# Weighted values of 16-head attention written by column strips of the TensorE array

## The chip, the cores and the metric

The kernel runs on one core of a Trainium2 chip. The metric is the time of one execution on the device, in microseconds. Beside the timed runs there is one execution under the hardware profiler, from which all rows below are taken.

## The reference

One gated cross-attention layer with a mixture of experts behind it, all in float32. There are 64 batches of 128 rows and 128 features, and a context of 77 rows with 64 features for each batch.

```
qh = (layernorm(x) @ Wq + bq)    # 16 heads of 8
kh = (ctx @ Wk + bk);  vh = (ctx @ Wv + bv)
attn = softmax(qh kh^T / sqrt(8))              # 128 x 77 a head
x = x + tanh(g_xattn) * ((attn vh) @ Wo + bo)
...
x = x + tanh(g_ffn) * experts(layernorm(x))    # best 2 of 8
```

## The kernel before

**Stages.** Constants are made and the first loads come in. Then comes the attention, one batch (a unit) a step. Behind it the rows are sorted by expert and written to DRAM, 72 tiles of 256 rows go through the experts, and the results are gathered and added.

**Steps of the attention stage.** Every engine runs its own program, written out by hand, and engines meet at semaphores. `steps` calls one function for each step k; a step works on several units at once, each at another point of its way: scores and maxima of unit k-1, weighted values and normalisation of unit k-2, the output projection of unit k-3, the gate logits of unit k-5, the query projection of unit k. Four units share one piece of context work (`quad`), done in four phases over four steps: transposes of the context (L1021), keys (L1027), values of rows 0 to 63 (L1031), values of rows 64 to 76 (L1038). All these matmuls and the projections L1072, L1074 and L1078 write one PSUM bank, `misc_ps`, so the next step's context work waits until VectorE has read the last projection (L709, L716, L722).

**The order on TensorE in a step** is: the context phase; `scores` (L965, 12 matmuls on four tiles of 32 rows); `turn_weights` of the second half of the heads (L987, L991, L992); `weighted(0)`; three transposes (L1056 to L1061); `less_maxima(0)` (L977); `weighted(1)`; the projections; `less_maxima(1)`; the transpose of the sums back (L1086); `turn_weights` of the next unit's first half.

**The weighted values.** The 16 heads are worked as two halves (x = 0, 1) of eight. `p` holds the exponentials of one half, 8 x 64 columns for the context rows 0 to 63 and 8 x 13 columns for the other rows. Transposed (`pt`), the first part makes four chunks of 128 partitions, each a pair of heads; the rest is a fifth chunk of 104 partitions. `weighted(x)` multiplies the five chunks with `v_rest` and `v_pairs` and adds them up in 128 partitions of `av_ps`: 64 partitions of values of the eight heads and 64 with their sums of exponentials, which come from columns of ones. In `v_pairs` each head has a block of 128 columns, almost all zeros, and the window of 128 columns that a chunk takes slides over them, so that the pair lands at its place:

```
first = x * CH * 128 + c * (128 - 2 * DK)
last = nc.tensor.matmul(sums, pairs[:, first:first + 128], ...,
                        start=False, stop=(c == CH - 1))
```

ScalarE copies the sums to `oT` (L567), TensorE transposes them back (L1086), and VectorE takes reciprocals (L728) and multiplies (L731) into `cc`.

**Other lines that the prediction speaks of.** L550 and L675 put the values of rows 0 to 63 into `v_pairs`, L680 the masked values of the other rows into `v_rest`. VectorE's order in a step is: maxima of the scores (L653), context phase, copy of transposed weights (L661), moments (L690, L694, L700), second maxima, L705, L709, L716, L722, L728, L731, and the statistics L740 and L746. GpSimd takes the power L430 between L700 and L705. ScalarE's L571 makes the high part of the queries, which L709 takes from the whole. In the constants VectorE zeroes `km`, `v_pairs` (L632), `v_rest` (L633) and a PSUM bank, and writes the columns of ones (L637, L638, L644); TensorE's first wait is for the last of them. The late stages use the memory of `v_pairs` under the name `late`.

## Time and profile before

| | |
|---|---|
| time, median of 3 runs | 971.14 us (969.33 to 971.93) |
| profiled execution | 969.2 us, span from first to last instruction 967.5 us |
| busy share of the span | TensorE 72%, its weight loads 67%, VectorE 67%, ScalarE 41%, GpSimd 52% |
| granted clock of TensorE, mean of the span | 0.87 |

PE is TensorE's matmuls, PEld its weight loads, DVE is VectorE, ACT ScalarE, POOL GpSimd. L1007 is line 1007 of the kernel. Matmuls are pipelined: one lasts longer in the record than the step from one start to the next, and their ends are modelled, so starts are the surer numbers. Neighbouring instructions of a line are merged into one row with their count; a row of a timeline begins with its start and its length. One multiplication of two f32 operands appears as two weight loads and two matmuls.

### The profile page before, as it was taken

The page shows a single profiled execution, that of the slowest core. Times are in us where ns is not written, and L with a number is a line of the kernel's source. Part 1 is how long each engine was busy: PE and PEld are TensorE (multiplying, and loading weights), DVE is VectorE, ACT ScalarE, POOL GpSimd, SP SyncE. Part 2 cuts the span into 40 slices and gives each one's busy share as a digit, 9 for nine tenths or more (in the row PEclk, how much of TensorE's full clock was granted, in tenths as well). Part 3 has the DMA queues.
Part 4 walks back from the last instruction along what each step waited for, and adds up shares of the span by engine and source line. Part 5 has one row for each costly group of instructions (what it writes and reads, how often), then busy time and mean ns, then how long its engine had stood idle before and what let it go on. Part 6 is the DMA issues. An engine that isn't in the chain of part 4 may idle for free.

```text
span 967.5 us, 21927 instructions
## 1 busy us (share of the span) xinstructions
PE 693.3 (72%) x6162; PEld 647.6 (67%) x6162; DVE 647.5 (67%) x1944; ACT 392.0 (41%) x997; POOL 502.6 (52%) x626
## 2 busy tenths in 40 slices
PE   2799999999999999999300000002999999999900
PEld 1689899898989889898200000002999999999900
DVE  5788888888888888887662222225667666666658
ACT  1355555555555555555300000001555555555500
POOL 0555454555455454555127777774555555555510
PEclk9999999999999999999655555555999999999965
DMA  2000111110101166100001111111222222222269
GB/s 64 26 5 27 37 59 36 58 36 34 57 31 30 36 209 142 34 2 2 0 12 54 52 52 52 52 52 47 71 76 77 78 76 76 76 76 76 66 226 309
DMA packets 71586, 62.44 MB, mean 65 GB/s; under 512 B 16514, under 2 KB 65156, under 8 KB 71556
## 3 DMA queue, kind: packets, MB, share of 16 engines
q1 hardware_dynamic: 43680, 30.20, 10.8%
q0 software_dynamic: 8704, 17.91, 5.6%
q10 hardware_dynamic: 19172, 13.98, 4.6%
q8 instruction: 14, 0.23, 0.1%
q14 instruction: 16, 0.13, 0.0%
HBM read 30.46 MB, written 31.60 MB: 64 GB/s over the span
## 4 chain that ended last, share of the span: by engine, by line
PE 71%; issue 10%; POOL 8%; DVE 6%; DMA 2%; DVEq 1%; ACT 1%; POOLq 0%; SPq 0%
PE pair_ps L1132 13%; PE av_ps L1007 12%; POOL routed L476 8%; PE pair_ps L987 5%; PE s_ps L965 4%; PE s_ps L977 4%; PE s_ps L1122 4%; PE s_ps L1121 4%; PE s_ps L1123 4%; PE av_ps L1003 3%; PE misc_ps L1031 2%; PE misc_ps L1038 2%; PE misc_ps L1108 2%; PE misc_ps L1072 2%; PE misc_ps L1074 1%
## 5 line engine op out<-in xcount | busy, mean ns | idle before, releaser
L488 POOL DMA_INDIRECT expert_out<-v_pairs,row_now x144 | 142.2, 987 | 116.6 <-DVE v_pairs L901 93.6
L476 POOL DMA_INDIRECT routed<-v_pairs,slot_now x128 | 126.0, 984 | 68.4 <-issue 36.6
L1108 PE MATMUL misc_ps<-ident,v_pairs 128*128 128x128 f32 x144 | 28.3, 279 | 183.4 <-DMA v_pairs<-routed 182.4
L430 POOL TENSOR_TENSOR rstd<-var_eps,half_power 128x2 f32 (+1 forms) x69 | 48.3, 700 | 201.7 <-DVE var_eps L700 201.7
L613 ACT ACTIVATE v_pairs<-s_ps,v_pairs 128x256 f32<-128x256 f32 x288 | 112.8, 474 | 75.3 <-PE s_ps L1123 75.3
L1108 PEld LDWEIGHTS misc_ps<-ident,v_pairs 128*128 128x128 f32 x144 | 18.3, 144 | 184.7 <-issue 184.7
L1132 PE MATMUL pair_ps<-v_pairs 128*128 128x128 f32 x1152 | 140.1, 275 | 0.0
L1007 PE MATMUL av_ps<-pt,v_pairs 128*128 128x128 f32 x1024 | 135.2, 275 | 0.0
L1132 PEld LDWEIGHTS pair_ps<-v_pairs 128*128 128x128 f32 x1152 | 134.8, 192 | 0.1
L1007 PEld LDWEIGHTS av_ps<-pt,v_pairs 128*128 128x128 f32 x1024 | 124.5, 191 | 0.0
L653 DVE TENSOR_REDUCE mx<-s_ps 128x8 fp32r<-128x616 f32 x128 | 102.2, 798 | 25.3 <-PE s_ps L965 23.3
L604 ACT ACTIVATE xgT<-misc_ps 128x256 fp32r<-128x256 f32 x72 | 27.6, 383 | 222.8 <-PE misc_ps L1108 222.8
L845 DVE TENSOR_SCALAR v_pairs<-xs,rstd,shift 128x256 f32 (+1 forms) x64 | 26.6, 415 | 118.4 <-DMA routed<-v_pairs,slot_now 118.3
L1121 PE MATMUL s_ps<-xgT,w_now 128*128 128x256 f32 x288 | 88.1, 306 | 0.0
L532 ACT ACTIVATE pt<-pair_ps 128x384 f32<-128x384 f32 x128 | 63.3, 494 | 60.5 <-PE pair_ps L987 58.6
L705 DVE SCALAR_TENSOR_TENSOR shift<-moments,rstd 128x2 f32 (+1 forms) x69 | 69.3, 1004 | 22.7 <-POOL rstd L430 22.7
L1122 PE MATMUL s_ps<-xgT,w_low_now 128*128 128x256 f32 x288 | 82.0, 285 | 0.0
L1123 PE MATMUL s_ps<-xgT_low,w_now 128*128 128x256 f32 x288 | 81.9, 284 | 0.0
L438 POOL TENSOR_TENSOR km<-kst,headmask 128x616 fp32r<-128x616 f32 x64 | 78.0, 1218 | 0.0
L524 ACT ACTIVATE p<-s_ps 128x512 f32<-128x512 f32 x128 | 76.2, 595 | 0.7 <-PE s_ps L977 0.7
L560 ACT ACTIVATE tT<-misc_ps 128x384 f32<-128x384 f32 (+2 forms) x69 | 32.2, 467 | 87.2 <-PE misc_ps L1061 79.8
L987 PE MATMUL pair_ps<-ident,p 128*128 128x128 f32 x384 | 66.8, 283 | 0.5 <-ACT pt L532 0.5
(153 smaller groups left out, 1700.4 us busy)
## 6 DMA issues: line engine op xcount, KB each, us to landing
routed<-empty ACTq DMA_DIRECT2D x12, 774.0 KB, 4.6
v_pairs<-routed SPq DMA_DIRECT2D x72, 129.0 KB, 2.1
v_pairs<-expert_out SPq DMA_DIRECT2D x16, 512.0 KB, 5.7
xs<-in_x SPq DMA_DIRECT2D x8, 512.0 KB, 3.8
arena<-in_L_ffn_W SPq DMA_DIRECT2D x2, 2048.0 KB, 10.9
out_x<-xs ACTq DMA_DIRECT2D x16, 256.0 KB, 5.9
expert_out<-v_pairs,row_now POOLq DMA_INDIRECT x144
arena<-in_L_ffn_W SPq DMA_DIRECT2D x4, 512.0 KB, 6.6
```

Source lines behind the costliest of these rows:

```text
L438: nc.gpsimd.tensor_tensor(km[:, u % 2, :, :, 0:KV], kst[:, place_, :, j * KV:(j + 1) * KV].bitcast(F32).unsqueeze(2).broadcast_to([128, 2, ...
L476: nc.gpsimd.indirect_dma_start(out=routed, out_offset=bass.IndirectOffsetOnAxis(ap=slot_now[:, u, c:c + 1], axis=0), in_=nrow[:, u, c, :], ...
L488: nc.gpsimd.indirect_dma_start(out=expert_out, out_offset=bass.IndirectOffsetOnAxis(ap=row_now[:, u, s_:s_ + 1], axis=0), in_=yb[:, u, s_, ...
L524: nc.scalar.activation(p[:, x, 0:HALF * HI].rearrange("q (t r k) -> q t r k", t=2, k=HI), scores[:, :, :, 0:HI], ACT.Exp, scale=SCALE)
L613: nc.scalar.activation(hT[:, v, c, :], st_ps[:, v, c // 2, (c % 2) * TILE:(c % 2 + 1) * TILE], ACT.Gelu_apprx_tanh, bias=wbuf[:, v, O_B1 + ...
L653: nc.vector.tensor_reduce(mx[:, x, :], s_ps[:, 2 * x:2 * x + 2, 0:CH * LK].rearrange("q t (r k) -> q t r k", k=LK)[:, :, :, 0:KV], AX.X, A ...
L987: last = nc.tensor.transpose(pair_ps[:, 0, c * T:(c + 1) * T], p[:, x, c * T:(c + 1) * T], ident[:, :])
L1007: last = nc.tensor.matmul(sums, pairs[:, first:first + 128], pt[:, x, c * T:(c + 1) * T], start=False, stop=(c == CH - 1))
L1121: nc.tensor.matmul(dst, high, xgT[:, v, :], start=True, stop=False)
L1122: nc.tensor.matmul(dst, low, xgT[:, v, :], start=False, stop=False)
L1123: last = nc.tensor.matmul(dst, high, xgT_low[:, v, :], start=False, stop=True)
L1132: last = nc.tensor.matmul(pair_ps[:, u, s_ * D:(s_ + 1) * D], hT[:, u, c, s_ * 128:(s_ + 1) * 128], wbuf[:, u, O_W2 + c * D:O_W2 + (c + 1) ...
```

## The change

The result of a half is laid out otherwise. The 128 partitions of `av_ps` are four groups of 32 (`CT`), one for each pair of heads: 16 partitions of values and 16 of sums. The fifth chunk still writes all 128 partitions first, with a full-width `v_rest` in the new order. Then each of the four paired chunks is multiplied with 32 columns of `v_pairs` and adds into its own 32 partitions only, which makes it a matmul on one 32-column strip of the array. `v_pairs` has 32 columns a head instead of 128 and becomes a part of `late`, which is now a tensor of its own. The mask `restmask` is written out to 64 columns, and the views of `rden`, `av_ps` and `cc` follow the new order.

```diff
--- before.py
+++ after.py
@@ -34,8 +34,9 @@
     HALF = HEADS // 2
     RK = KV - HI
     RR = HALF * RK
-    HVALS = HALF * DK
     CH = 4
+    PAIR = 2 * DK
+    CT = 2 * PAIR
     SCALE = float(1.0 / (DK ** 0.5))
 
     E, _, F = W1.shape
@@ -73,7 +74,7 @@
         neg_ident = sb("neg_ident", [128, 128], F32R)
         head16 = sb("head16", [128, HEADS])
         headmask = sb("headmask", [128, CH])
-        restmask = sb("restmask", [RR, HALF])
+        restmask = sb("restmask", [RR, HALF * DK])
         wq = sb("wq", [D, D])
         bq_col = sb("bq_col", [D, 1])
         wk = sb("wk", [DC + 1, D])
@@ -93,14 +94,13 @@
         ctx_rest = sb("ctx_rest", [DC + 1, CB, RR])
         kst = sb("kst", [128, 2, 2, CB * KV], F32R)
         km = sb("km", [128, 2, 2, CH, LK], F32R)
-        v_pairs = sb("v_pairs", [128, 2, CB, HALF, 128])
         v_rest = sb("v_rest", [RR, 2, CB, 2, 128])
         qst = sb("qst", [D, 2, 2, T], F32R)
         mx = sb("mx", [T, 2, HALF], F32R)
         p = sb("p", [T, 2, HALF * KV])
         pt = sb("pt", [128, 2, (CH + 1) * T])
         oT = sb("oT", [128, 2 * T])
-        rden = sb("rden", [T, 2, HALF])
+        rden = sb("rden", [T, HALF, 2])
         cc = sb("cc", [T, 2, D])
         tT = sb("tT", [128, 3 * T])
         stats1 = sb("stats1", [T, 6])
@@ -155,10 +155,11 @@
                 return view.rearrange("p (a b) -> p a b", b=dims[1])
             return view.rearrange("p (a b c) -> p a b c", b=dims[1], c=dims[2])
 
-        late = v_pairs[:, :, :, :, :].rearrange("p u b j c -> p (u b j c)")
         O_XG = max(2 * BUNDLE + 2 * FC * TILE, PICKS * RB * 2 * D)
         O_YB = O_XG + 2 * SUB * (D + 1)
         O_NROW = O_YB + 2 * SUB * D
+        late = sb("late", [128, O_NROW + ROWS_DEEP * 2 * (D + 1)])
+        v_pairs = late[:, 0:2 * CB * HALF * CT].rearrange("p (u b j c) -> p u b j c", u=2, b=CB, j=HALF)
         wbuf = part(late, 0, 2, BUNDLE)
         hT = part(late, 2 * BUNDLE, 2, FC, TILE)
         picked = part(late, 0, PICKS, RB, 2 * D)
@@ -399,9 +400,9 @@
                                          base=DK - 1, pattern=[[DK, HEADS]], channel_multiplier=-1))
             make(nc.gpsimd.memset(restmask[:, :], 1.0))
             make(nc.gpsimd.affine_select(out=restmask[:, :], in_=restmask[:, :], compare_op=ALU.is_ge, fill=0.0,
-                                         base=0, pattern=[[-RK, HALF]], channel_multiplier=1))
+                                         base=0, pattern=[[-RK, HALF], [0, DK]], channel_multiplier=1))
             make(nc.gpsimd.affine_select(out=restmask[:, :], in_=restmask[:, :], compare_op=ALU.is_ge, fill=0.0,
-                                         base=RK - 1, pattern=[[RK, HALF]], channel_multiplier=-1))
+                                         base=RK - 1, pattern=[[RK, HALF], [0, DK]], channel_multiplier=-1))
 
             def routing_consts(k):
                 if k == 0:
@@ -633,17 +634,18 @@
             nc.vector.memset(v_rest[:, :, :, :, :], 0.0).then_inc(masks_made, 1)
             nc.vector.memset(pair_ps[:, 1, :], 0.0).then_inc(masks_made, 1)
             dve.wait_ge(masks_made, 5)
-            pairs = v_pairs[:, :, :, :, :].rearrange("p u b j c -> p (u b j) c")
-            nc.vector.memset(pairs[0:HI, :, HVALS:HVALS + DK], 1.0).then_inc(masks_made, 1)
-            nc.vector.memset(pairs[HI:128, :, HVALS + DK:HVALS + 2 * DK], 1.0).then_inc(masks_made, 1)
+            pairs = v_pairs.rearrange("p u b j c -> p (u b j) c")
+            nc.vector.memset(pairs[0:HI, :, PAIR:PAIR + DK], 1.0).then_inc(masks_made, 1)
+            nc.vector.memset(pairs[HI:128, :, PAIR + DK:CT], 1.0).then_inc(masks_made, 1)
             dve.wait_ge(const_made, 5)
             nc.vector.tensor_reduce(headmask[:, :], head16[:, :].rearrange("p (t r) -> p r t", r=CH),
                                     AX.X, ALU.add).then_inc(masks_made, 1)
             dve.wait_ge(const_made, 8)
             dve.wait_ge(masks_made, 6)
             nc.vector.tensor_copy(
-                v_rest[:, :, :, :, HVALS:128].rearrange("p u b x (h d) -> p (u b x) h d", d=DK),
-                restmask[:, :].unsqueeze(1).unsqueeze(3).broadcast_to([RR, 2 * CB * 2, HALF, DK])).then_inc(masks_made, 1)
+                v_rest[:, :, :, :, :].rearrange("p u b x (c s d) -> p (u b x) c s d", s=2, d=PAIR)[:, :, :, 1],
+                restmask[:, :].rearrange("p (c d) -> p c d", d=PAIR).unsqueeze(1).broadcast_to(
+                    [RR, 2 * CB * 2, CH, PAIR])).then_inc(masks_made, 1)
 
             def step(k, u, turn):
                 def maxima(x):
@@ -678,10 +680,10 @@
                     if phase == 3:
                         dve.wait_ge(v_rest_ps, c + 1)
                         nc.vector.tensor_tensor(
-                            v_rest[:, buf, :, :, 0:HVALS].rearrange("p b x (h d) -> p (b x) h d", d=DK),
-                            misc_ps[0:RR, :].rearrange("p (a h c) -> p a h c", h=HALF, c=DK),
-                            restmask[:, :].unsqueeze(1).unsqueeze(3).broadcast_to([RR, 2 * CB, HALF, DK]),
-                            ALU.mult).then_inc(v_rest_done, 1)
+                            v_rest[:, buf].rearrange("p b x (c s d) -> p (b x) c s d", s=2, d=PAIR)[:, :, :, 0],
+                            misc_ps[0:RR, :].rearrange("p (a c d) -> p a c d", c=CH, d=PAIR),
+                            restmask[:, :].rearrange("p (c d) -> p c d", d=PAIR).unsqueeze(1).broadcast_to(
+                                [RR, 2 * CB, CH, PAIR]), ALU.mult).then_inc(v_rest_done, 1)
                 if has(k, 2):
                     turned(k - 2, 1)
                 if has(k, -1):
@@ -723,14 +725,14 @@
                                             ALU.add).then_inc(logit_done, 1)
                 if has(k, 2):
                     b = k - 2
-                    back = av_ps[:, 2 * T:4 * T].rearrange("p (x s h d) -> p x s h d", x=2, s=2, d=DK)
+                    back = av_ps[:, 2 * T:4 * T].rearrange("p (j s h d) -> p j s h d", j=HALF, s=2, d=DK)
                     dve.wait_ge(back_ps, b + 1)
                     nc.vector.reciprocal(rden[:, :, :], back[:, :, 1, :, 0]).then_inc(rden_done, 1)
                     dve.wait_ge(rden_done, b + 1)
                     at(dve, turn_ps, k)
                     nc.vector.tensor_tensor(
-                        cc[:, u % 2, :].rearrange("p (x h d) -> p x h d", x=2, d=DK), back[:, :, 0],
-                        rden[:, :, :].unsqueeze(3).broadcast_to([T, 2, HALF, DK]), ALU.mult).then_inc(cc_done, 1)
+                        cc[:, u % 2, :].rearrange("p (j h d) -> p j h d", j=HALF, d=DK), back[:, :, 0],
+                        rden[:, :, :].unsqueeze(3).broadcast_to([T, HALF, 2, DK]), ALU.mult).then_inc(cc_done, 1)
                 if has(k, -2):
                     if u == XB - 2:
                         dve.wait_ge(x_in, turn * 16 + 32)
@@ -998,14 +1000,12 @@
                         at(pe, cc_done, b)
                     pe.wait_ge(ptA_sb, 2 * b + (x + 1))
                     pe.wait_ge(ptB_sb, 2 * b + (x + 1))
-                    sums = av_ps[:, x * T:(x + 1) * T]
-                    pairs = v_pairs[:, buf, j].rearrange("p j c -> p (j c)")
-                    nc.tensor.matmul(sums, v_rest[:, buf, j, x, :], pt[0:RR, x, 4 * T:5 * T], start=True, stop=False)
+                    nc.tensor.matmul(av_ps[:, x * T:(x + 1) * T], v_rest[:, buf, j, x, :], pt[0:RR, x, 4 * T:5 * T],
+                                     start=True, stop=False, skip_group_check=True)
                     for c in range(CH):
-
-                        first = x * CH * 128 + c * (128 - 2 * DK)
-                        last = nc.tensor.matmul(sums, pairs[:, first:first + 128], pt[:, x, c * T:(c + 1) * T],
-                                                start=False, stop=(c == CH - 1))
+                        last = nc.tensor.matmul(av_ps[c * CT:(c + 1) * CT, x * T:(x + 1) * T],
+                                                v_pairs[:, buf, j, x * CH + c, :], pt[:, x, c * T:(c + 1) * T],
+                                                start=False, stop=True, skip_group_check=True)
                     last.then_inc(av_done, 1)
 
                 if has_quad(k):
```

## Rows read from the trace of the kernel before

**Rows 1.** The page: the chain that ended last, by engine and line.
```profile
PE 71%; issue 10%; POOL 8%; DVE 6%; DMA 2%; DVEq 1%; ACT 1%; POOLq 0%; SPq 0%
PE pair_ps L1132 13%; PE av_ps L1007 12%; POOL routed L476 8%; PE pair_ps L987 5%; PE s_ps L965 4%; PE s_ps L977 4%; PE s_ps L1122 4%; PE s_ps L1121 4%; PE s_ps L1123 4%; PE av_ps L1003 3%; PE misc_ps L1031 2%; PE misc_ps L1038 2%; PE misc_ps L1108 2%; PE misc_ps L1072 2%; PE misc_ps L1074 1%
```
**Rows 2.** Busy time of each engine by stage, us and instructions.
```profile
core 0: us, PE busy (x) PEld busy (x) DVE busy (x) ACT busy (x) POOL busy (x), PEclk, DMA share, GB/s
...
39.00:464.00 425.00, 421.96 (x3905) 383.38 (x3904) 350.46 (x1008) 237.26 (x610) 221.02 (x319) 1.00 0.16 48
```
**Rows 3.** Timeline of TensorE in one step, start and length in us.
```profile
255.55 0.39 PE L1003 MATMUL av_ps<-pt,v_rest 104*128 104x128 f32 x2
...
257.28 0.39 PE L1003 MATMUL av_ps<-pt,v_rest 104*128 104x128 f32 x2
257.50 1.06 PE L1007 MATMUL av_ps<-pt,v_pairs 128*128 128x128 f32 x8
258.39 0.39 PE L1072 MATMUL misc_ps<-tT,wq 128*128 128x128 f32 x2
```
**Rows 4.** Timeline of VectorE: L705 and L709 over five steps.
```profile
245.72 0.35 DVE L709 SCALAR_TENSOR_TENSOR qst<-misc_ps,bq_col,qst 128x128 fp32r<-128x128 f32 x1 [0.67 <-ACT qst L571]
...
251.29 1.03 DVE L705 SCALAR_TENSOR_TENSOR shift<-moments,rstd 128x2 f32 x1 [0.32 <-POOL rstd L430]
252.47 0.35 DVE L709 SCALAR_TENSOR_TENSOR qst<-misc_ps,bq_col,qst 128x128 fp32r<-128x128 f32 x1
...
272.99 0.35 DVE L709 SCALAR_TENSOR_TENSOR qst<-misc_ps,bq_col,qst 128x128 fp32r<-128x128 f32 x1 [0.67 <-ACT qst L571]
```
**Rows 5.** Waits of VectorE, 50 to 460 us: total, times, longest.
```profile
DVE qst L709 <- ACT qst L571: 14.9, 27, 1.0
```
**Rows 6.** TensorE's groups by shape, whole span: busy us, mean ns.
```profile
L1007 PE MATMUL av_ps<-pt,v_pairs 128*128 128x128 f32 x1024 | 135.2, 275 | 0.0
...
L1007 PEld LDWEIGHTS av_ps<-pt,v_pairs 128*128 128x128 f32 x1024 | 124.5, 191 | 0.0
...
L965 PEld LDWEIGHTS s_ps<-km,qst 32*128 32x128 f32 x768 | 29.1, 185 | 13.7 <-issue 8.6
```
**Rows 7.** Timeline of TensorE around the scores, read in short windows.
```profile
254.10 0.28 PE L1031 MATMUL misc_ps<-wv,ctx_pairs 65*128 65x128 f32 x1
254.31 0.41 PE L965 MATMUL s_ps<-km,qst 32*128 32x312 f32 x4
...
254.56 0.46 PE L965 MATMUL s_ps<-km,qst 32*128 32x312 f32 x8
...
254.70 0.31 PE L965 MATMUL s_ps<-km,qst 32*128 32x312 f32 x3
...
254.94 0.44 PE L987 MATMUL pair_ps<-ident,p 128*128 128x128 f32 x2
```
**Rows 8.** Timeline of the constants, several engines.
```profile
3.99 6.88 DVE L632 MEMSET v_pairs<- 128x8192 f32 x1 [1.66 <-issue]
11.25 1.76 DVE L633 MEMSET v_rest<- 104x2048 f32 x1 [0.38 <-issue]
...
15.74 0.75 PE L1021 MATMUL misc_ps<-ident,ctx_rows 77*65 77x77 f32 x4 [15.74 <-DVE v_rest L644]
...
1.26 0.28 POOL L393 TENSOR_SCALAR_AFFINE_SELECT ident<-ident 128x128 f32<-128x128 f32 x1 [0.24 <-POOL ident L392]
...
2.74 0.19 POOL L403 TENSOR_SCALAR_AFFINE_SELECT restmask<-restmask 104x8 f32<-104x8 f32 x1
...
2.63 0.46 ACTq L498 DMA_DIRECT2D wv<-in_L_xattn_bv  x1
...
6.89 1.28 ACT L540 ACT_TABLE_LOAD   x1 [6.89 <-issue]
```
**Rows 9.** VectorE's groups in four steps, 240.0 to 267.2 us: mean ns.
```profile
L680 DVE TENSOR_TENSOR v_rest<-misc_ps,restmask 104x512 f32<-104x512 f32 x1 | 0.7, 681 | 0.0
...
L755 DVE COPY ctx_pairs<-ctxT 65x512 f32<-65x512 f32 x1 | 0.4, 414 | 0.0
```

## The prediction

> **What bounds the kernel now.** I read the page's shares and its chain first [rows 1]: TensorE carries 71% of the chain, and the two largest pieces are the expert multiplication L1132 and the one that the change rewrites, L1007. The stage table [rows 2] then says where L1007 can matter: in the attention stage, 39 to 464 us, TensorE is busy 421.96 of 425.00 us at a granted clock of 1.00 (the 2.4 GHz level), with VectorE at 350.46. The stages behind it hold no instruction that the change touches, so they keep their time.
>
> Inside the stage I read one step of the TensorE queue [rows 3]. The weighted values come twice: after 255.55 and after 257.28. Eight starts of L1007 (two for each f32 multiplication) lie between 257.50 and the next line's start at 258.39: 0.89 us, 0.11 us a start. I call this 0.89 W. TensorE goes from line to line without a pause, so whatever is added to W lengthens each of the 64 steps by twice that.
>
> What is taken from W is another matter. Four steps make a cycle, as one phase of the context work is done in each. VectorE's L709 shows its length [rows 4]: from 245.72 to 272.99, 27.27 us. L709 needs ScalarE's L571, which needs TensorE's projection behind both W; but it also stands behind L705, which waits for GpSimd's L430. In three of the four steps L705 ends 0.13 to 0.15 us before L709 starts (252.32 and 252.47 in the rows; two more such pairs lie between them and 272.99). Only the fourth has slack: 0.67 us. And nothing in the way from L709 by L722, the next step's matmuls on the same PSUM bank, the scores, the maxima and L430 back to L705 passes through a W. So a shorter W can give about 0.67 + 3 x 0.13 = 1.06 us a cycle, 16 cycles: 17 us. The waits of VectorE [rows 5] say nearly the same by themselves: L709 waited for L571 14.9 us in total between 50 and 460 us. I take 14.9 us as the most that the stage can give, however short W becomes. Losses have no such cap.
>
> **The change, part by part.** *The strips.* The count stays: 1024 starts of L1007 [rows 6], but each loads 32 columns instead of 128, and the four chunks are four different tiles of the array. The trace has no column strip. The nearest rows are the scores, which use four tiles of 32 rows [rows 6, 7]. At 254.31 four of them start together, four more at 254.56, the last at 254.70: tiles do run side by side, and a second use of a tile waits for the first. They also show what it costs to change the shape of the tile: the last full-array start of L1031 is at 254.10, so the first score comes 0.21 us later where 0.11 is the usual step (+0.10); the second wave comes 0.25 later where the third comes 0.14 later (+0.11, the loads standing open); the next full-array line L987 comes 0.24 after the last wave where 0.14 would do (+0.10); its second start lies at about 254.94 + 0.44 - 0.28 = 255.10, 0.16 later instead of 0.11 (+0.05). One round trip is 0.36 us. Now there is one such trip a step, for the scores; the change adds two, one around each W.
>
> The Trainium skill, TensorEngine Tiling (Array Packing), section Key Properties, speaks against the change here: a change of tiling mode, not of the tile, drains TensorE. The trace agrees, with these 0.36 us; without a drain the 5 steps below would be 0.55 us and the stage at its cap.
>
> Next, how far the strips overlap. The instructions of one chunk stand next to each other, two for each multiplication, both on the same strip; the scores change tile at each instruction. If starts stay in order, the second half of a chunk waits 0.11 us for the first, and then the next chunk's first half can start beside it: 5 steps instead of 8. W then is 0.36 + 5 x 0.11 = 0.91 us against 0.89. The open load (0.11) was seen on loads of 128 columns and 185 ns [rows 6]; for 32 columns I take half, an estimate, which makes W 0.85: 0.04 us less each, 0.08 a step, less than the slack of every step. Over 64 steps: 5.1 us gained. Bounds: two steps only (all first halves side by side, then all second ones), 0.36 + 0.22 = 0.58 us, a gain of 0.31 that VectorE caps; and no overlap, 0.36 + 8 x 0.11 = 1.24 us, a loss of 0.35. I stay near 5 steps because in-order starts that wait only for their own tile are what the three waves show.
>
> The Trainium skill, TensorE: Matmul & The Clock Gate, Part 3, gives 2.38 times for three column tiles. By that W would be 0.89 / 2.38 + 0.36 = 0.73 us, an estimate, and the time about 955 us. No run here has shown column tiles.
>
> *The first multiplication L1003* keeps its size and its two starts; it stays a full-array one, so the change of shape falls between it and the strips. *The zeroing of v_pairs* shrinks from 8192 to 2048 columns. It takes 6.88 us [rows 8] and stands on the path: VectorE goes through its constants in order, and the first TensorE instruction waits until 15.74 us for L644, the last of them. The zeroing of v_rest, 2048 columns, takes 1.76 us in the same list. So 5.1 us go. Nothing else holds the start at 10.6 us, as far as rows show: GpSimd's masks end at 2.93 us, the last of the four weight loads that TensorE needs first is issued by 3.09, and ScalarE's table load ends at 8.17 [rows 8]. If the gap of 0.38 us ahead of L633 (nothing visible is waited for) grew with the shift, 4 us would be left; I take 5.1.
>
> *Edits costed at nothing.* The mask restmask gets 64 columns instead of 8: GpSimd's L401 and L403 take 0.19 each, its select over 128 columns 0.28 [rows 8], so at most 0.3 us more in a queue that ends 7 us before anyone needs it. L550, L675, L728, L731 and L680 [rows 9] move as many elements as before in runs of 8 or 16. L680 could gain from a mask without a repeated element; its bound is the 0.41 us of the copy L755 of as many elements [rows 9], 0.27 less in one step of four, 4 us in all. Were it slower by as much, the cycle would pay the same 4 us, as L680 stands between the maxima and L661 in VectorE's queue. I take zero. The separate tensor for the late stage moves no work.
>
> **The sum.** The profiled execution took 969.2 us, span 967.5, so 1.7 us lie around it. 969.2 - 5.1 (zeroing) - 5.1 (strips) = 959.0 us. The median of the runs, 971.1, lies 1.9 us (0.2%) above that execution, so the forecast for a median is 961 us, and the rivals are counted from 971.1 too.
>
> **The rivals.** *Strips do not overlap enough (slower).* The strips share all rows, unlike the scores' tiles, and each of 6 to 8 steps is paid in turn. W is 0.36 + 0.66 to 0.88 = 1.02 to 1.24, 0.13 to 0.35 more, times 128: 17 to 45 us lost, 5 gained: 983 to 1011 us. It decides from W = 0.89 + 5.1 / 128 = 0.93 us on, as there the zeroing is eaten up. For it: only row tiles are seen to overlap. Against it: full-array starts, which all share their rows, have loads of 191 ns hidden in a step of 0.11 [rows 3, 6], so a load under way holds nobody up. The Trainium skill, TensorE: Matmul & The Clock Gate, Part 3, says that a load overlaps matmuls in flight only where the row group differs; by that the strips' loads would stand open and this rival would hold. The full-array loads of this trace do not bear that out.
>
> *Strips overlap fully.* Two or three steps, W 0.58 to 0.69; VectorE becomes the bound with the cap of 14.9 us: 971.1 - 5.1 - 14.9 = 951 us. For it: the first wave of the scores, four at once. Against it: the order of halves in a chunk.
>
> *No tile at all.* The 32 columns run as a narrow use of the whole array: no drain, no overlap, W 0.89 as before, 966 us from the zeroing alone.
>
> **How the numbers follow.** In-order overlap as summed: 0.46, its own range 957 to 969 (W from 0.91 to 0.81; at 0.08 less, three steps give 0.13 and one 0.16, 8.8 us). Not enough overlap: 0.30. Full overlap: 0.16. No tile: 0.08. Runs of this kernel lie within 0.3% of one another, so I call 0.3%, 2.9 us, the bound of no change. Faster: 0.62 (0.40 of the first, all of the third, 0.06 of the last). Same: 0.06. Slower: 0.32. The range goes from 949, just below full overlap, to 992, which takes in the first third of the slower case and leaves out 0.2.
>
> **What would show it.** The first TensorE instruction at about 10.6 us instead of 15.74. In a step, the second start of a chunk about 0.11 us behind its first, the next chunk's first within a few hundredths of that second one, and 0.85 us from the first strip to the line behind the strips, seen best at the second W of a step. L709 in the three tight steps still right behind L705 or waiting less; the 14.9 us of waits down to about 10. Four steps in 26.95 us. If the cycle is longer than 27.27, the strips queue up; if it is near 26.3 with L709 never waiting, they overlap fully. The prediction is wrong above all if the change of shape costs another amount around column strips than around row tiles, or if the granted clock in this stage falls below 1.00.

## Result and the profile after

The changed kernel takes 940.82 us (median of 4 runs, 940.5 to 942.33) against 971.07 us (4 runs, 969.33 to 971.93): a ratio of 0.9694, 95% interval 0.9677 to 0.9711. The forecast was 961 us in a range of 949 to 992, so the time lies below the range. The sign was right, the size was not: 30.25 us came where 10 were expected. The profiled execution took 940.99 us, span 939.2, which is 28.3 us less than the span of before.

The page's chain, its shares by engine and its costliest lines, answers to [rows 1]:

```profile
PE 40%; DVE 21%; issue 20%; POOL 12%; DMA 3%; DVEq 2%; POOLq 1%; ACT 1%; SPq 0%
PE pair_ps L1132 14%; POOL routed L477 7%; DVE shift L707 5%; POOL rstd L431 4%; PE s_ps L1121 4%; PE s_ps L1123 4%; PE s_ps L1122 4%; PE s_ps L967 4%; DVE pt L663 2%; PE misc_ps L1031 2%; PE misc_ps L1038 2%; DMA routed<-late,slot_now 2%; PE misc_ps L1108 2%; DVE xs L929 2%; DVE var_eps L702 1%
```

The weighted values, 12% of the chain before, are no longer among its costliest lines, and TensorE fell from 71% to 40%. VectorE (L707, L663) and GpSimd's L431 have come in. The expert multiplication L1132 is as before.

The stage table, attention only, answers to [rows 2]:

```profile
33.00:440.00 407.00, 379.07 (x3919) 296.65 (x3917) 351.09 (x1018) 231.56 (x612) 223.01 (x322) 1.00 0.17 50
```

TensorE is busy 379.07 us where it was 421.96, and now stands idle for 28 of 407 us; VectorE has the same 351 us. The granted clock is 1.00 in both, so it explains nothing.

TensorE's timeline of one half, with a narrower window of the same place, answers to [rows 3]:

```profile
241.82 0.39 PE L1003 MATMUL av_ps<-pt,v_rest 104*128 104x128 f32 x2
242.14 0.42 PE L1006 MATMUL av_ps<-pt,late 128*32 128x128 f32 x8
242.50 0.49 PE L1072 MATMUL misc_ps<-tT,wq 128*128 128x128 f32 x2
242.82 0.39 PE L1074 MATMUL misc_ps<-wo,tT 128*128 128x128 f32 x2
...
241.94 0.27 PE L1003 MATMUL av_ps<-pt,v_rest 104*128 104x128 f32 x1
242.14 0.32 PE L1006 MATMUL av_ps<-pt,late 128*32 128x128 f32 x4
...
242.27 0.29 PE L1006 MATMUL av_ps<-pt,late 128*32 128x128 f32 x4
```

Four of the eight starts come together at 242.14, the other four 0.13 us later at 242.27: two steps, not five. From the first to the line behind them (L1072) it is 0.36 us against 0.89; every second half between 60 and 400 us shows the same. The price of the change of shape lies around this: the first strip comes 0.20 us after the last full-array start (241.94 to 242.14, where 0.11 is usual), and L1074 comes 0.32 us behind L1072 where it took 0.23. So I compare the whole stretch, L1003 to L1074: 1.34 us before (257.28 to 258.62), 1.00 now. In the sense of the prediction's W, which had the change of shape in it, W is 0.89 - 0.34 = 0.55 us.

Where the 28.3 us of the span lie is read from three places. First, the start; TensorE's first instruction and VectorE's constants, answering to [rows 8]:

```profile
2.71 1.76 DVE L633 MEMSET late<- 128x2048 f32 x1 [0.38 <-issue]
4.85 1.76 DVE L634 MEMSET v_rest<- 104x2048 f32 x1 [0.38 <-issue]
...
9.34 0.75 PE L1021 MATMUL misc_ps<-ident,ctx_rows 77*65 77x77 f32 x4 [9.34 <-DVE v_rest L645]
```

It starts at 9.34 instead of 15.74: 6.4 us. Second, the 64 queries of the stage. L709 of before (L711 after), each by source line, with its first and last start:

```profile
L709 DVE SCALAR_TENSOR_TENSOR qst<-misc_ps,bq_col,qst x64: 339/351/352, 29.6 to 454.2; 128x128 fp32r<-128x128 f32 x64
```

```profile
L711 DVE SCALAR_TENSOR_TENSOR qst<-misc_ps,bq_col,qst x64: 336/339/351, 23.2 to 427.8; 128x128 fp32r<-128x128 f32 x64
```

From first to last it was 424.6 us and is 404.6: 20.0 us. VectorE's timeline of a step of after answers to [rows 4]; L711 hardly waits for ScalarE any more (0.3 us in total between 50 and 430 us), and it starts by its record before L707 has ended:

```profile
249.73 1.05 DVE L707 SCALAR_TENSOR_TENSOR shift<-moments,rstd 128x2 f32 x1 [0.30 <-POOL rstd L431]
250.70 0.34 DVE L711 SCALAR_TENSOR_TENSOR qst<-misc_ps,bq_col,qst 128x128 fp32r<-128x128 f32 x1
```

Third, the steps behind the last of them, up to the router's count (L1101, 486.3 before and 458.2 now): 32.1 and 30.4 us, 1.7 less. What is left, 0.2 us, lies behind. The medians differ by 1.9 us more: the profiled execution of before lay 1.7 us below its median, that of after 0.2 above.

### The profile page after: what moved, and what is told of

It reads as the page before. It is cut to its first block, busy times and chain, and to the rows that moved or that the text cites. A ratio compares the mean times of both kernels' runs of the same rounds, so it can differ in the third digit from the quotient of the medians.

```text
span 939.2 us, 21927 instructions
## 1 busy us (share of the span) xinstructions
PE 648.6 (69%) x6162; PEld 559.6 (60%) x6162; DVE 640.9 (68%) x1944; ACT 385.7 (41%) x997; POOL 503.7 (54%) x626
## 4 chain that ended last, share of the span: by engine, by line
PE 40%; DVE 21%; issue 20%; POOL 12%; DMA 3%; DVEq 2%; POOLq 1%; ACT 1%; SPq 0%
PE pair_ps L1132 14%; POOL routed L477 7%; DVE shift L707 5%; POOL rstd L431 4%; PE s_ps L1121 4%; PE s_ps L1123 4%; PE s_ps L1122 4%; PE s_ps L967 4%; DVE pt L663 2%; PE misc_ps L1031 2%; PE misc_ps L1038 2%; DMA routed<-late,slot_now 2%; PE misc_ps L1108 2%; DVE xs L929 2%; DVE var_eps L702 1%
## 5 line engine op out<-in xcount | busy, mean ns | idle before, releaser
L489 POOL DMA_INDIRECT expert_out<-late,row_now x144 | 142.1, 987 | 116.8 <-DVE late L903 93.9
L477 POOL DMA_INDIRECT routed<-late,slot_now x128 | 126.0, 985 | 68.4 <-issue 35.7
L1108 PE MATMUL misc_ps<-ident,late 128*128 128x128 f32 x144 | 28.2, 279 | 183.5 <-DMA late<-routed 182.4
L614 ACT ACTIVATE late<-s_ps,late 128x256 f32<-128x256 f32 x288 | 112.9, 475 | 75.3 <-PE s_ps L1123 75.3
L431 POOL TENSOR_TENSOR rstd<-var_eps,half_power 128x2 f32 (+1 forms) x69 | 48.3, 700 | 172.5 <-DVE var_eps L702 172.5
L1132 PE MATMUL pair_ps<-late 128*128 128x128 f32 x1152 | 140.1, 275 | 0.0
L1132 PEld LDWEIGHTS pair_ps<-late 128*128 128x128 f32 x1152 | 134.8, 192 | 0.2
L1108 PEld LDWEIGHTS misc_ps<-ident,late 128*128 128x128 f32 x144 | 18.3, 145 | 184.8 <-issue 184.7
L847 DVE TENSOR_SCALAR late<-xs,rstd,shift 128x256 f32 (+1 forms) x64 | 26.5, 415 | 118.1 <-DMA routed<-late,slot_now 118.0
L707 DVE SCALAR_TENSOR_TENSOR shift<-moments,rstd 128x2 f32 (+1 forms) x69 | 69.4, 1005 | 22.7 <-POOL rstd L431 22.7
L890 DVE CAST w_now<-arena 128x512 fp32r x72 | 36.7, 510 | 44.4 <-PE s_ps L1123 26.0
L979 PE MATMUL s_ps<-mx,neg_ident 128*128 128x312 f32 x256 | 66.2, 341 | 0.0
```

The lines of the kernel that those rows point to most:

```text
L431: nc.gpsimd.tensor_tensor(rstd[:, k + 1, :], var_eps[:, :], half_power[:, :], ALU.pow).then_inc(rstd_done, 1)
L477: nc.gpsimd.indirect_dma_start(out=routed, out_offset=bass.IndirectOffsetOnAxis(ap=slot_now[:, u, c:c + 1], axis=0), in_=nrow[:, u, c, :], ...
L489: nc.gpsimd.indirect_dma_start(out=expert_out, out_offset=bass.IndirectOffsetOnAxis(ap=row_now[:, u, s_:s_ + 1], axis=0), in_=yb[:, u, s_, ...
L614: nc.scalar.activation(hT[:, v, c, :], st_ps[:, v, c // 2, (c % 2) * TILE:(c % 2 + 1) * TILE], ACT.Gelu_apprx_tanh, bias=wbuf[:, v, O_B1 + ...
L707: nc.vector.scalar_tensor_tensor(out=shift[:, k + 1, :], in0=moments[:, :, 0], scalar=-1.0, in1=rstd[:, k + 1, :], op0=ALU.mult, op1=ALU.m ...
L1132: last = nc.tensor.matmul(pair_ps[:, u, s_ * D:(s_ + 1) * D], hT[:, u, c, s_ * 128:(s_ + 1) * 128], wbuf[:, u, O_W2 + c * D:O_W2 + (c + 1) ...
```

## The experiments

All times stand beside runs of the kernel before on the same chip (medians 970.37 and 970.46 us; 971.76 for the one run beside uneven_strips). Ratios and intervals are against these.

**zero_wide**: the strips as they are, the zeroing as wide as before.

```diff
-        late = sb("late", [128, O_NROW + ROWS_DEEP * 2 * (D + 1)])
+        late = sb("late", [128, 8192])
-            nc.vector.memset(v_pairs[:, :, :, :, :], 0.0).then_inc(masks_made, 1)
+            nc.vector.memset(late[:, 0:8192], 0.0).then_inc(masks_made, 1)
```

> The changed kernel, but zeroing 8192 columns of late in the constants, as the kernel before did, where 2048 are needed. Theory (the saving is the zeroing of 2048 columns for 8192, 5.1 us, and 1.3 us of gap ahead of it): the first TensorE instruction goes back from 9.3 to about 15.7 us, the attention stage is as long as in the changed kernel, 947.2 us. Rival (the gap ahead of the zeroing has to do with where it stands, not with its width): 945.9 us. Rival (the start is hidden behind loads): 940.8 us.

Measured: 947.54 us (4 runs), ratio 0.9759 (0.9735 to 0.9782). TensorE starts at 15.74 again, and L711 runs from 29.6 to 434.1, 404.5 us as with the small zeroing. So the start is worth 6.7 us by the medians, 6.4 by the trace, and it adds to the stage without touching it. VectorE's row:

```profile
3.99 6.88 DVE L633 MEMSET late<- 128x8192 f32 x1 [1.66 <-issue]
```

**zero_half**: half of that width, one run.

```diff
-        late = sb("late", [128, O_NROW + ROWS_DEEP * 2 * (D + 1)])
+        late = sb("late", [128, 8192])
-            nc.vector.memset(v_pairs[:, :, :, :, :], 0.0).then_inc(masks_made, 1)
+            nc.vector.memset(late[:, 0:4096], 0.0).then_inc(masks_made, 1)
```

> The changed kernel, zeroing 4096 columns of late in the constants. It tells what the gap ahead of the zeroing goes by, 0.38 us for 2048 columns and 1.66 us for 8192. By width: between the two, about 0.8 us. By a step between the widths: 0.38 or 1.66 us. The zeroing itself 3.5 us, 942 to 944 us in all.

Measured: 945.03 us (one run). The time of one run says little here; VectorE's row and TensorE's start at 11.47 us decide:

```profile
3.14 3.47 DVE L633 MEMSET late<- 128x4096 f32 x1 [0.80 <-issue]
```

The idle time ahead of a zeroing, which the profile gives no releaser for, is 0.38, 0.80 and 1.66 us ahead of 2048, 4096 and 8192 columns. It goes with the width, about a fifth of the instruction's own 1.76, 3.47 and 6.88 us. That is the part of the 6.4 us that the forecast of 5.1 missed: 1.66 - 0.38 = 1.28 us.

**two_strips and one_strip**: the same eight starts on two strips, or all on one. The sums of several pairs of heads then fall into the same partitions; the number and the size of the instructions stay.

The edit of two_strips, then that of one_strip:

```diff
-                        last = nc.tensor.matmul(av_ps[c * CT:(c + 1) * CT, x * T:(x + 1) * T],
+                        last = nc.tensor.matmul(av_ps[(c % 2) * CT:(c % 2 + 1) * CT, x * T:(x + 1) * T],
```

```diff
-                        last = nc.tensor.matmul(av_ps[c * CT:(c + 1) * CT, x * T:(x + 1) * T],
+                        last = nc.tensor.matmul(av_ps[0:CT, x * T:(x + 1) * T],
```

> The changed kernel, but the four chunks use only two strips (chunks 0 and 2 the first, 1 and 3 the second), so the sums are put together wrongly. Theory A (each strip has its own order, and a half waits only for what stands ahead of it on its own strip): starts come in four pairs, about 0.11 us from pair to pair, and the stretch from the first strip to the line behind the second half's weighted values grows from 0.35 to about 0.57 us; of 0.44 us more a step VectorE hides about 0.2, so about 955 us. Theory B (starts keep the order of the program): single starts at both ends and pairs between, five steps, about 0.68 us, about 965 us. Rival (the gain of the strips was that 32 columns are cheaper, not that strips run side by side): 941 us.

> The changed kernel, but all four chunks use the first strip, so the sums are put together wrongly. No strips side by side are left, only the change of the array's shape and the narrow loads. Theory (the gain is strips side by side): eight starts 0.11 us apart, 1.0 us or more from the first strip to the line behind, longer than the 0.89 before as two changes of shape a step come on top: 985 to 1000 us, slower than the kernel before. Rival (32 columns are cheaper in themselves): 0.35 us as in the changed kernel and 941 us.

Measured: two_strips 949.63 us (2 runs), ratio 0.9779 (0.9748 to 0.9809); one_strip 998.76 us (2 runs), ratio 1.0285 (1.0252 to 1.0317). TensorE's timeline of one half, two_strips first, one_strip behind:

```profile
244.88 0.39 PE L1003 MATMUL av_ps<-pt,v_rest 104*128 104x128 f32 x2
245.19 0.63 PE L1006 MATMUL av_ps<-pt,late 128*32 128x128 f32 x8
245.75 0.49 PE L1072 MATMUL misc_ps<-tT,wq 128*128 128x128 f32 x2
246.08 0.39 PE L1074 MATMUL misc_ps<-wo,tT 128*128 128x128 f32 x2
```

```profile
247.96 0.39 PE L1003 MATMUL av_ps<-pt,v_rest 104*128 104x128 f32 x2
248.28 1.06 PE L1006 MATMUL av_ps<-pt,late 128*32 128x128 f32 x8
249.27 0.49 PE L1072 MATMUL misc_ps<-tT,wq 128*128 128x128 f32 x2
```

On two strips the starts come in four pairs, 0.56 us to L1072; on one strip they come singly, 0.99 us. So a strip takes a start every 0.11 us or so, and different strips side by side. One strip gives the prediction's slower rival: the stretch L1003 to L1074 is 1.64 us against 1.34, all of it the change of shape, 0.30 us a half, and the kernel is 28 us slower. The surprise was the time of two_strips, 949.6 where 955 stood: TensorE needs more time there than in the changed kernel, and the stage paid for a third of it only (the numbers are in the table below).

**uneven_strips**: does a start pass others that wait? One chunk on strip 1, the other three on strip 0; one run.

```diff
-                        last = nc.tensor.matmul(av_ps[c * CT:(c + 1) * CT, x * T:(x + 1) * T],
+                        g = 1 if c == 1 else 0
+                        last = nc.tensor.matmul(av_ps[g * CT:(g + 1) * CT, x * T:(x + 1) * T],
```

> The changed kernel, but chunk 1 alone uses the second strip, and chunks 0, 2 and 3 the first, so the sums are put together wrongly. The four starts together and four 0.13 us later of the changed kernel fit two orders, and so do the four pairs on two strips. Theory A (each strip takes its own instructions as they come, and a start passes others that wait for another strip): two starts together at the beginning (chunks 0 and 1), two together 0.13 us later (their second halves), then four single ones, six steps, about 0.78 us. Theory C (all first halves are started in the order of the chunks, then all second halves): a pair, two single starts, a pair, two single starts, also six steps. Theory B (the order of the program, both halves of a chunk next to each other): first start single, then a pair, seven steps, about 0.89 us. Time 964 to 975 us.

Measured: 972.18 us (one run, beside 971.76). TensorE's timeline of one half, read in windows that end at 249.40, 249.50 and 249.58 us, and in one that holds the last start alone (the count is of the starts so far, the length runs to the end of the last of them):

```profile
249.33 0.30 PE L1007 MATMUL av_ps<-pt,late 128*32 128x128 f32 x2
...
249.33 0.41 PE L1007 MATMUL av_ps<-pt,late 128*32 128x128 f32 x4
...
249.33 0.52 PE L1007 MATMUL av_ps<-pt,late 128*32 128x128 f32 x5
...
249.90 0.27 PE L1007 MATMUL av_ps<-pt,late 128*32 128x128 f32 x1
...
250.10 0.49 PE L1073 MATMUL misc_ps<-tT,wq 128*128 128x128 f32 x2
```

Two starts by 249.40, four by 249.50, five by 249.58: a pair, a pair, and then four single starts 0.11 us apart, the last at 249.90. The rows don't name the strip of a start; that a pair is on two strips follows from one_strip, where a strip takes one start at a time. If each multiplication had to make both its starts before the next one began, the first start would stand alone, since the second needs the same strip; if all first halves went ahead of all second ones, single starts would follow the first pair. So the waiting second half of chunk 0 does not hold up chunk 1 on the other strip. The Trainium skill, TensorE: Matmul & The Clock Gate, Part 3, says that matmuls start and end strictly in the order of the program. Whether these rows break that rule stays open: they do if the halves are matmuls of their own that stand in the queue chunk by chunk, as the prediction took it, but they do not if each multiplication counts as one, or if the halves stand there already interleaved, and no row shows the queue. That tiles work independently, as TensorEngine Tiling (Array Packing), Key Properties, has it in the Trainium skill, the rows bear out.

**km_early**: GpSimd makes its wide product `km` at the head of its step, ahead of `rstd`, so that VectorE's L707 no longer runs beside it (L707 had 1039 ns for 128x2 elements).

The block that moves is GpSimd's, whole with its waits:

```diff
             def step(k, u, turn):
-                if has_norm(k):
-                    pool.wait_ge(var_done, k + 2)
...
-                    nc.gpsimd.tensor_tensor(rstd[:, k + 1, :], var_eps[:, :], half_power[:, :],
-                                            ALU.pow).then_inc(rstd_done, 1)
                 if has(k, 0):
                     place_, j = half_of(u, 0)
...
                         ALU.mult).then_inc(km_done, 1)
+                if has_norm(k):
+                    pool.wait_ge(var_done, k + 2)
...
+                    nc.gpsimd.tensor_tensor(rstd[:, k + 1, :], var_eps[:, :], half_power[:, :],
+                                            ALU.pow).then_inc(rstd_done, 1)
```

> The changed kernel, but GpSimd makes km at the head of its step instead of between the power and the scaling. The wide GpSimd multiplication that makes km (1.2 us) now runs while VectorE works on shift (L707, 1.04 us, but 0.17 in the constants where GpSimd is idle). Theory (VectorE's chain is the bound of the changed kernel, and L707 is stretched by GpSimd's work beside it): shift falls to about 0.2 us, VectorE waits at L711 for ScalarE again, and the step shortens by 0.15 to 0.25 us, where TensorE takes over: 925 to 931 us. Rival (the stretch moves to another VectorE instruction): 941 us, another row longer by as much. Rival (L707 is long by itself): 941 us and L707 still at 1.04.

Measured: 940.24 us (4 runs), ratio 0.9683 (0.9659 to 0.9708), no different from the change alone. VectorE's groups of L707, after first, km_early behind (count, busy us and mean ns, idle):

```profile
L707 DVE SCALAR_TENSOR_TENSOR shift<-moments,rstd 128x2 f32 x48 | 49.9, 1039 | 15.0 <-POOL rstd L431 15.0
```

```profile
L707 DVE SCALAR_TENSOR_TENSOR shift<-moments,rstd 128x2 f32 x48 | 7.7, 161 | 15.0 <-POOL rstd L442 15.0
```

The suspected cost was real: L707 falls from 1039 to 161 ns. But L711 then waits 44.4 us for ScalarE (0.3 in after), so the time saved on L707 became a wait. The theory that L707 alone bounds the new kernel falls. Its rival, that the stretch moves to another instruction, holds at least in part: the copy L757 takes 870 ns where it took 604 in after.

**context_first**: VectorE's context copy of the step (L672, L677 or L682) goes ahead of the first maxima.

```diff
-                if has(k, 1):
-                    maxima(0)
                 if has_quad(k):
                     c, _, phase = quad(k, u, turn)
...
                                 [RR, 2 * CB, CH, PAIR]), ALU.mult).then_inc(v_rest_done, 1)
+                if has(k, 1):
+                    maxima(0)
```

The reason was in the waits of TensorE and VectorE of the changed kernel, 50 to 430 us (total, times, longest):

```profile
PE misc_ps L1056 <- DVE kst L672: 8.3, 14, 0.7
PE misc_ps L1056 <- DVE v_rest L682: 5.0, 14, 0.4
PE misc_ps L1056 <- DVE late L677: 4.4, 12, 0.5
...
DVE mx L655 <- PE s_ps L967: 20.0, 30, 0.8
```

TensorE waits 17.7 us for a copy that stands in VectorE's queue behind maxima(0), which itself waits 20.0 us for TensorE's scores.

> The changed kernel, but VectorE does its part of the context work (L672, L677, L682) ahead of the first maxima of its step instead of behind them. Theory (the changed kernel is bound by the chain scores, first maxima, context part on VectorE, transposes L1056, projections, L572, L711): the 17.7 us in which TensorE waits at L1056 for VectorE go, as the context part now runs in the 0.8 us in which VectorE waits for the scores; three steps of four get shorter by 0.3 to 0.5 us: 921 to 927 us. Rival (the stretched shift L707 alone bounds it): TensorE waits elsewhere, 938 us or more. Rival (TensorE is still the bound): 941 us.

Measured: 927.23 us (4 runs), ratio 0.955 (0.953 to 0.957), beating both kernels and just above the theory's range of 921 to 927. L1056's waits for these copies are gone but for 0.2 us, and VectorE's wait for the scores falls to 3.0 us. L711 runs from 23.2 to 413.4: 390.2 us. Of the four steps of a cycle two got about 0.55 us shorter, not three.

**both_orders**: the two reorderings together, on the changed kernel. **both_orders_wide**: the same two on the kernel before.

> The changed kernel with km made at the head of GpSimd's step and the context part ahead of the maxima. Making km early by itself took nothing off though shift fell from 1.04 to 0.16 us. Theory (two chains of VectorE work are about equally long, one through shift and one through the context part and L1056, so only both together are worth something): clearly less than with the context part alone, 905 to 918 us, with TensorE again busy for over 0.97 of the attention stage. Rival (TensorE takes over at once): the same as with the context part alone.

> The kernel before (weighted values on the whole array) with the same two reorderings of GpSimd and VectorE. Theory (before the change TensorE is the bound of the attention stage, busy 422 of 425 us, so a shorter chain on VectorE frees nothing): 966 to 971 us, within 0.5% of the kernel before. Rival (the VectorE chain was the bound before as well): 10 us or more less than 971.

Measured: both_orders 926.66 us (4 runs), ratio 0.9547 (0.9529 to 0.9564), so hardly less than context_first. The 905 to 918 us of the theory did not come; the rival's time, the same as with the context part alone, did. both_orders_wide took 969.61 us (10 runs), ratio 0.9982 (0.9967 to 0.9997), within the 0.3%. Their stage rows, both_orders first:

```profile
33.00:423.00 390.00, 380.65 (x3904) 296.69 (x3903) 301.45 (x1017) 232.86 (x611) 222.05 (x322) 1.00 0.18 52
```

```profile
39.00:464.00 425.00, 421.96 (x3908) 384.29 (x3905) 293.17 (x1007) 237.34 (x610) 219.41 (x317) 1.00 0.16 48
```

On the kernel before, VectorE's 57 us less of work (350.46 to 293.17) buys 1 us at most by the medians: TensorE was the bound there, at 421.96 of 425.00. A little is hidden in that: four steps fell from 27.23 to 27.06 us in the regular part of the stage (defined below), 2.0 us over twelve such cycles, but near the start TensorE was slow for longer, with starts 0.21 us apart in this row of both_orders_wide:

```profile
40.68 1.91 PE L1007 MATMUL av_ps<-pt,v_pairs 128*128 128x128 f32 x8
```

On the changed kernel the same two edits buy 14 us, and TensorE is busy 380.65 of 390.00 us. With both reorderings on either side, the change is worth 969.61 - 926.66 = 42.95 us; 6.4 of these are the start, 36.6 the strips. The second step of the stage alone took 9.63 us in the trace of both_orders_wide and 5.97 in that of both_orders, so 42.95 and 36.6 may be some us too high.

## Why the prediction went wrong, point by point

The stretch L1003 to L1074 gives one scale for all these kernels. Its price at TensorE is 128 halves times the difference to 1.34 us, and 6.4 us come off for the start; from 971.1 us the time would be:

| kernel | stretch, us | by TensorE alone | measured |
|---|---|---|---|
| one_strip | 1.64 | 971.1 + 38.4 - 6.4 = 1003.1 | 998.8 |
| uneven_strips | 1.42 | 971.1 + 10.2 - 6.4 = 974.9 | 972.2 |
| two_strips | 1.20 | 971.1 - 17.9 - 6.4 = 946.8 | 949.6 |
| after | 1.00 | 971.1 - 43.5 - 6.4 = 921.2 | 940.8 |
| both_orders | 1.00 | 921.2 | 926.7 |

Down to two strips TensorE's price is paid or given back within 4.3 us. From two strips to four TensorE gains 25.6 us more, and the kernel 8.8.

The table takes both halves of a step alike. In the first half the strips are followed by the transposes, and from L1003 to L1059, where nothing is waited for, it is 1.23 us before, 0.84 after and 1.47 in one_strip: 0.39 gained and 0.25 lost instead of 0.34 and 0.30. With that the column would read 999, 971, 944, 918 and 918. But in the changed kernel that stretch is 1.27 us in the median, where before it was 1.25: there the first half's gain went into L1056's waits for VectorE.

- **The step that failed first: "If starts stay in order, the second half of a chunk waits 0.11 us for the first ... 5 steps instead of 8."** The waiting second half does not hold up the next chunk (uneven_strips), and there are two steps. The term "5.1 us gained" for the strips was built on W = 0.85; in the same sense W is 0.55. The two-step bound that the prediction gave, 0.58, was nearly that, and the rival *Strips overlap fully* had the mechanism: it was given 0.16.
- **The step that failed second: "14.9 us as the most that the stage can give".** The stage gave 20.0 us and the steps behind it 1.7. Of the 10 us that even that rival's 951 us was too many, 6.8 are this cap, 1.3 the zeroing, and the rest the 1.9 by which the medians differ more than the profiled executions. The list of waits had 27 entries for the 64 steps, so the tight steps' 0.13 us were not in it. And VectorE starts its next instruction about 0.08 us ahead of the recorded end of the last (above, L707 ends by its row at 250.78 and L711 starts at 250.70), so a gap in the trace understates the slack by as much: 0.67 + 0.08 = 0.75 in the loose step, 0.13 + 0.08 = 0.21 in a tight one. This can be held against the 48 regular steps, from the ninth start of L709 (L711 after) to the 57th. The loose step became 0.74 us shorter and two of the tight ones 0.22 each, as this slack says. The third tight one, the step whose context phase is the keys, gained nothing (6.69 and 6.71 us). Four steps took 26.06 us instead of 27.23: 1.17 less, not far from the 1.06 that the prediction had counted, and near its own sign of full overlap, 26.3. The regular steps gave 14.1 us of the 20.0, the first eight gave 2.0 and the last seven 3.9 (0.73 for each of the last four, in which no context work is left). The prediction's other way of counting, 17 us for 16 cycles, was the better one.
- **The zeroing**: the mechanism was right and the term mis-sized, 5.1 us for 6.4. The prediction had named the gap ahead of L633, but only as a risk against it; it shrinks with the width (zero_half).
- **What held.** TensorE was the bound of the stage (both_orders_wide), and the stages behind keep their time. Once the strips are short enough, TensorE's own work no longer sets the step; the way that the prediction named does, from L711 by L724, the context work on TensorE, the scores, the maxima and L431 back to L707 (chain below). The edits costed at nothing cost nothing that shows: L680, now L682, takes 682 ns after 681.
- **The change of shape** costs 0.30 us in the second half of a step around column strips and 0.25 in the first (one_strip), where 0.36 was taken from row tiles.
- **The slower rival** had the right price for the wrong case: its 983 to 1011 us are what one_strip takes (998.8). Strips that share rows do run side by side. The rival *No tile at all* is out by the same rows.

The chain that bounds the changed kernel, over one step:

```profile
288.17 0.87 DVE shift L707
...
289.14 0.16 DVE qst L711
...
289.58 0.16 DVE logits L724
...
289.87 1.15 PE misc_ps L1031 x8
291.02 0.69 PE s_ps L967 x8
...
294.22 0.69 POOL rstd L431
...
295.06 0.86 DVE shift L707
```

No strip lies on it. Why the step of the keys gained nothing shows in a copy that VectorE makes ahead of that step's maxima, L755 before and L757 after, beside GpSimd's last product, before first:

```profile
246.79 0.46 POOL L463 TENSOR_TENSOR xs<-xs,bo_rows 128x128 f32 x1
247.60 0.41 DVE L755 COPY ctx_pairs<-ctxT 65x512 f32<-65x512 f32 x1
...
258.05 0.46 POOL L464 TENSOR_TENSOR xs<-xs,bo_rows 128x128 f32 x1
258.13 0.66 DVE L757 COPY ctx_pairs<-ctxT 65x512 f32<-65x512 f32 x1
```

Before, the copy starts when GpSimd is done; now the two run side by side, and the copy takes 631 ns in the mean instead of 413 (50 to 430 us), as much as that step should have gained. In two_strips it takes 413 ns and the step 6.55 us. No run tried this by itself.

Why km_early alone moves nothing can be read from the same steps: two of the four got 0.12 us shorter, the loose one stayed, and that of the keys got 0.18 longer (6.71 to 6.89), where the copy L757 meets GpSimd's wide product. L711 then waits for ScalarE's L572, and so for the projections behind L1056, which still waits for the context copies behind maxima(0): for L672 12.3 us, where it was 8.3. This second way is thus hardly shorter than the one through L707, and context_first shortens both.

What stays open is what bounds both_orders: TensorE is busy 380.65 of 390.00 us, and the time is 5.5 us above TensorE's price alone, or 9 above the 918 that counts the two halves apart.

## What to carry to other kernels

Before a cap is put on what a faster engine can give, count the slack of every step, the tight ones too, and those at the ends of the stage; a list of waits holds only the gaps that were long enough to be listed. Then look at which instructions will run side by side once an engine runs earlier: here a copy that grew by 0.22 us is as much as one step in four failed to gain. When the bound moves to another engine, look for a ring, an instruction that waits in one queue ahead of the one that the other engine waits for: here, one block moved ahead of such a wait was worth 14 us behind the change. Here column strips pay when consecutive small matmuls lie on different strips; all on one strip, they cost more than the full array did.

## What the runs showed that was not expected

- The second half of a multiplication, waiting for its column strip, does not hold up the next multiplication on another strip: pair, pair, four singles in uneven_strips.
- Eight f32 starts on four strips take 0.35 us up to the next line, on two 0.56, on one 0.99; the full array took 0.89.
- VectorE stands idle ahead of a wide zeroing, the longer the wider it is: 0.38, 0.80 and 1.66 us for 2048, 4096 and 8192 columns.
- A VectorE instruction on 128x2 elements takes 1039 ns where GpSimd's product of 128x616 elements follows `rstd`, and 161 ns when that product is made earlier (km_early).
